# Down products of routed units in pairs, on two row halves of the array

**Trace summary.** How to read it: one execution, slowest core, us unless ns; L and a number is a source line. 1 busy time by engine, 2 the same in 40 slices (tenths; PEclk the granted TensorE clock), 3 DMA queues, 4 the chain that set the end, 5 groups by cost and what they waited for, 6 DMA issues and landing times.

```text
span 372.8 us, 9402 instructions
## 1 busy us (share of the span) xinstructions
PE 348.6 (93%) x3653; PEld 154.9 (42%) x3653; DVE 203.5 (55%) x511; ACT 233.8 (63%) x399; POOL 8.3 (2%) x25
## 2 busy tenths in 40 slices
PE   7989999779999999999998999879979999999994
PEld 7445555423222222222236647634433443354331
DVE  8899998964243234223355874775423543633341
ACT  3789999988999999999995673510312222132210
POOL 3500000000000000000000000000000000000000
PEclk9999999869999999999999999998989999999997
DMA  7612200000000000000006999940956899999920
GB/s 250 236 58 81 92 0 0 2 0 2 3 3 0 0 0 0 0 0 0 0 4 217 362 330 357 322 157 9 323 178 203 289 332 352 350 342 343 336 54 28
DMA packets 18110, 52.32 MB, mean 140 GB/s; under 512 B 1216, under 2 KB 4768, under 8 KB 18080
## 3 DMA queue, kind: packets, MB, share of 16 engines
q1 hardware_dynamic: 18080, 51.91, 42.1%
HBM read 72.19 MB, written 0.26 MB: 194 GB/s over the span
## 4 chain that ended last, share of the span: by engine, by line
PE 71%; DVE 19%; ACT 4%; issue 3%; DMA 2%; SPq 1%; ACTq 0%; DVEq 0%
PE proj L549 18%; PE scores L540 12%; PE proj L801 11%; PE turn L839 9%; PE av L854 4%; PE scores L749 3%; DVE arena L1143 3%; DVE arena L1151 2%; PE scores L816 2%; DVE rs_h L1131 2%; DVE rs_y L1137 2%; PE scores L495 2%; DMA arena<-ctxT_dram 2%; PE scores L626 2%; DVE arena L1167 2%
## 5 line engine op out<-in xcount | busy, mean ns | idle before, releaser
L981 ACT ACTIVATE arena<-scores 128x1024 f32<-128x1024 f32 x128 | 118.3, 1246 | 3.5 <-PE scores L540 3.5
L549 PE MATMUL proj<-arena 128*18 128x256 f32 x1024 | 81.4, 391 | 0.3 <-ACT arena L981 0.3
L540 PE MATMUL scores<-arena 64*128 64x256 f16 x512 | 51.3, 280 | 2.9 <-ACT arena L981 2.1
L472 PE MATMUL proj<-arena 128*128 128x512 f16 x192 | 45.7, 379 | 0.0
L1266 DVE TENSOR_SCALAR arena<-proj 128x256 f32 (+1 forms) x16 | 6.8, 425 | 67.9 <-PE proj L549 67.9
L801 PE MATMUL proj<-arena 128*32 128x352 f32 x448 | 41.1, 486 | 1.9 <-issue 1.9
L1059 ACT ACTIVATE arena<-turn 128x256 f16<-128x256 f32 x28 | 10.7, 383 | 47.1 <-PE turn L839 47.1
L540 PEld LDWEIGHTS scores<-arena 64*128 64x128 f16 x512 | 15.0, 95 | 59.1 <-ACT arena L981 49.3
L839 PE MATMUL turn<-arena 128*32 128x256 f32 (+1 forms) x448 | 33.7, 390 | 0.0
L1379 DVE COPY arena<-scores 128x256 f32<-128x256 f32 x32 | 13.6, 424 | 30.3 <-PE scores L817 30.3
L549 PEld LDWEIGHTS proj<-arena 128*18 128x18 f32 x1024 | 17.2, 96 | 28.4 <-issue 27.3
(11 more groups left out here) (235 smaller groups left out, 465.4 us busy)
## 6 DMA issues: line engine op xcount, KB each, us to landing
arena<-moe_w_dram SPq DMA_DIRECT2D x16, 1920.0 KB, 11.8
arena<-moe_w_dram SPq DMA_DIRECT2D x48, 608.0 KB
arena<-ctxT_dram SPq DMA_DIRECT2D x8, 512.0 KB, 4.1
arena<-moe_w_dram SPq DMA_DIRECT2D x16, 192.0 KB, 13.8
arena<-shared_w_dram SPq DMA_DIRECT2D x1, 960.0 KB, 5.1
arena<-wkv_dram SPq DMA_DIRECT2D x1, 512.0 KB, 3.5
wqk_sb<-wqk_dram SPq DMA_DIRECT2D x1, 512.0 KB, 7.2
xres<-x_dram SPq DMA_DIRECT2D x1, 256.0 KB, 2.7
```

Source lines behind the costliest of these rows:

```text
L472: last = nc.tensor.matmul(pj[c % 2][:, :], ctx_hl[:, slot, ch, at:at + P], wkv_hl[:, wh, kt, :], start=(kt == 0 and n == 0), stop=(kt == K ...
L540: last = nc.tensor.matmul(sc[cp % 2][:, at:at + 256], k_stage[rows, slot, c * P:(c + 1) * P], q_stage[rows, slot, 0:256], start=True, stop ...
L549: last = nc.tensor.matmul(pj[slot][32 * j:32 * j + 2 * VW, 0:2 * P], v_stage[:, slot, 2 * cp + half, two * 2 * VW:(two + 1) * 2 * VW], pro ...
L981: nc.scalar.activation(probs[:, cp % 4, :], sc[cp % 2][:, :], ACT.Exp, scale=XD ** -0.5 / QK_UP ** 2).then_inc(probs_ready, 1)
```

**Starting point.**

- time, median of 3 runs: 378.39 us (378.14 to 380.28)
- the profiled execution: its own time, its span: 375.36 us, 372.8 us
- mean granted TensorE clock: 0.971
- busy: TensorE, its weight loads: 348.6 us (93%), 154.9 us (42%)
- busy: ScalarE, VectorE: 233.8 us (63%), 203.5 us (55%)
- chain that ended last: PE 71%, DVE 19%, ACT 4%, issue 3%, DMA 2%
- bytes by DMA: 52.32 MB

**Computes.**

```python
# E = 64 experts, TOPK = 6, FFN = 176, x: (256 tokens, 256)
scores = softmax(x @ gate_w.T)
topk_w, topk_ids = top_k(scores, 6); topk_w /= sum(topk_w)
comb = zeros(256, 64); comb[t, topk_ids] += topk_w
gu = einsum('th,efh->tef', x, w_gate_up); g, u = gu[..., :176], gu[..., 176:]
act = silu(g) * u * comb[:, :, None]
routed = einsum('tef,ehf->th', act, w_down)
shared = (silu(sg) * su) @ ws_down.T          # two shared experts, 352 wide
return x + routed + shared
```

**Modification.**

`down` is split. `shared_down` does a shared unit as before. `down_pair` does two routed units at once: first the 128-row halves of both, then their 48-row halves alternately, the first unit's on array rows 0 to 47, the second's on rows 64 to 111. The results go into two banks. For this the second unit's low down weights are loaded into partitions 64 to 111, its activations are turned so that they land there, and `actT` has four slots instead of two. `xgT` goes from four slots to three, and the turned picks go through `sc[0]` instead of `sc[1]`. The order of TensorE, ScalarE and VectorE is written by pairs: both splits of a pair stand behind `down_pair`, and the up product of the first routed unit stands ahead of `spread_weights(0, 2)`.

```diff
+XG_SLOTS = 3
+SIDE = 64
+def side_of(unit):
+    return SIDE * (ROUTED.index(unit) % 2)
...
+        def down_bank(k):
+            return (turn_bank[:, 0:D], sc[1][:, 512:512 + D])[(k - SHARED) % 2]
...
             def turn_places():
                 pe.wait_ge(comb_ready, 1)
-                pe.wait_ge(pick_taken, 1)
...
             def gather(n):
-                    pe.wait_ge(xg_ready, n)
+                    pe.wait_ge(pick_taken, n)
...
             def turn_picks(n):
-                if n == 1:
-                    pe.wait_ge(places_taken, 1)
-                if n > 0:
-                    pe.wait_ge(pick_taken, n)
-                dst = sc[1][:, 512:1024].bitcast(F16)
+                pe.wait_ge(xg_ready, n + 1)
+                dst = sc[0][:, 0:512].bitcast(F16)
...
-                nc.tensor.transpose(sc[1][0:FLO, P:2 * P], act_sb[k % 4][:, P:FFN], ident[:, :]).then_inc(act_turned, 1)
+                side = SIDE if k >= SHARED and (k - SHARED) % 2 else 0
+                nc.tensor.transpose(sc[1][0:side + FLO, P:2 * P], act_sb[k % 4][:, P - side:FFN],
+                                    ident[:, :]).then_inc(act_turned, 1)
...
+            def down_pair(p):
+                pair = [SHARED + 2 * p, SHARED + 2 * p + 1]
+                pe.wait_ge(act_taken, pair[1] + 1)
+                if p == 0:
+                    pe.wait_ge(more_split, 1)
                 else:
...
+                    pe.wait_ge(y_split, 2 * p)
+                for k in pair:
+                    slot, _ = ring_of(k)
+                    for j in range(QUAD):
+                        nc.tensor.matmul(down_bank(k)[j * SLOT:(j + 1) * SLOT, :],
+                                         actT[:, k % 4, j * SLOT:(j + 1) * SLOT], ring_w[slot][:, j, UP_W:EXP_W],
+                                         start=True, stop=False, tile_position=(0, j * SLOT), skip_group_check=True)
+                for j in range(QUAD):
+                    for k, side in zip(pair, (0, SIDE)):
+                        slot, _ = ring_of(k)
+                        last = nc.tensor.matmul(down_bank(k)[j * SLOT:(j + 1) * SLOT, :],
+                                                actT[side:side + FLO, k % 4, P + j * SLOT:P + (j + 1) * SLOT],
+                                                ring_d[slot][side:side + FLO, j, :], start=False, stop=True,
+                                                tile_position=(side, j * SLOT), skip_group_check=True)
+                        if j == QUAD - 1:
+                            last.then_inc(down_done, 1)
...
-            for k in range(SHARED, len(STEPS) + 3):
-                if k in PREPS:
-                    gather(PREPS[k])
-                    turn_picks(PREPS[k])
-                    spread_weights(PREPS[k], k - 1)
-                    quads += 1
-                step_of(k, quads)
+            for p in range(PAIR_COUNT + 2):
+                a, b = SHARED + 2 * p, SHARED + 2 * p + 1
+                if a in PREPS:
+                    quads += prepare(a)
+                if p < PAIR_COUNT and p > 0:
+                    up(a)
+                if a in PREPS:
+                    turn_picks(PREPS[a])
+                if p <= PAIR_COUNT:
+                    turn_act(a - 1, quads)
+                if p == 0:
+                    shared_down(2)
+                if p >= 2:
+                    put(a - 4)
+                if b in PREPS:
+                    quads += prepare(b)
+                if p < PAIR_COUNT:
+                    up(b)
+                if p == 0:
+                    shared_down(3)
+                    turn_picks(0)
+                if b in PREPS:
+                    turn_picks(PREPS[b])
+                if p >= 2:
+                    put(b - 4)
+                if p < PAIR_COUNT:
+                    turn_act(a, quads)
+                if 1 <= p <= PAIR_COUNT:
+                    down_pair(p - 1)
```

More of the change, by code:

```diff
@@ L87, in prep_step @@
     return min(steps_of(QUADS[n])) - 2
+PAIR_COUNT = len(ROUTED) // 2
+def side_of(unit):
+    return SIDE * (ROUTED.index(unit) % 2)
+assert all(side_of(("more", _u)) == 0 for _u in range(MORE_UNITS))
 PREPS = {prep_step(_n): _n for _n in range(1, len(QUADS))}
@@ L235, in perceiver @@
         ring_w = [a.rearrange("p (j n) -> p j n", j=QUAD)[:, :, 0:EXP_W] for a in ring_at]
-        ring_d = [a.rearrange("p (j n) -> p j n", j=QUAD)[0:FLO, :, EXP_W:EXP_W + D] for a in ring_at]
+        ring_d = [a.rearrange("p (j n) -> p j n", j=QUAD)[:, :, EXP_W:EXP_W + D] for a in ring_at]
         ring_all = [a.rearrange("p (j n) -> p j n", j=QUAD) for a in ring_at]
@@ L250, in perceiver @@
         room = carve(arena[:, 0:SCRATCH])
-        xgT = room(4 * KT * QUAD * P).rearrange("p (s k n) -> p s k n", s=4, k=KT)
+        xgT = room(XG_SLOTS * KT * QUAD * P).rearrange("p (s k n) -> p s k n", s=XG_SLOTS, k=KT)
         pick_out = room(4 * QUAD * P).bitcast(F16).rearrange("p (s u b n) -> p s u b n", s=4, u=QUAD, b=B)
@@ L257, in perceiver @@
         act_sb = [room(FFN), room(FFN), bv_sb[:, 0:FFN], bout_sb[:, 0:FFN]]
-        actT = room(2 * 2 * P).rearrange("p (s n) -> p s n", s=2)
+        actT = room(4 * 2 * P).rearrange("p (s n) -> p s n", s=4)
         less_top = sb("less_top", [P, B * SH])
@@ L360, in _, with load @@
                     load_ctx(slot, 2 * i + 2 + slot)
-            def load(slot, into, src_w):
+            def load(slot, into, src_w, side=0):
                 sp.dma_start(ring_w[slot][:, into, :], src_w[:, :, 0:EXP_W].rearrange("e p n -> p e n")).then_inc(
                     moe_in[slot], 16)
-                sp.dma_start(ring_d[slot][:, into, :], src_w[:, 0:FLO, EXP_W:].rearrange("e p n -> p e n")).then_inc(
+                sp.dma_start(ring_d[slot][side:side + FLO, into, :], src_w[:, 0:FLO, EXP_W:].rearrange("e p n -> p e n")).then_inc(
                     moe_in[slot], 16)
@@ L384, in _ @@
                 elif kind == "first":
-                    load(ring_slot(unit), slice(0, QUAD), moe_w[u * QUAD:(u + 1) * QUAD, :, :])
+                    load(ring_slot(unit), slice(0, QUAD), moe_w[u * QUAD:(u + 1) * QUAD, :, :], side_of(unit))
                 else:
@@ L801, in up @@
                             last = nc.tensor.matmul(up_bank(k)[j * SLOT:(j + 1) * SLOT, 0:2 * FFN],
-                                                    xgT[:, n % 4, kt, at:at + SLOT],
+                                                    xgT[:, n % XG_SLOTS, kt, at:at + SLOT],
                                                     ring_w[slot][:, j, kt * 2 * FFN:(kt + 1) * 2 * FFN],
@@ L816, in turn_act @@
                 nc.tensor.transpose(sc[1][:, 0:P], act_sb[k % 4][:, 0:P], ident[:, :])
-                nc.tensor.transpose(sc[1][0:FLO, P:2 * P], act_sb[k % 4][:, P:FFN], ident[:, :]).then_inc(act_turned, 1)
-            def down(k):
-                kind, u = STEPS[k]
+                side = SIDE if k >= SHARED and (k - SHARED) % 2 else 0
+                nc.tensor.transpose(sc[1][0:side + FLO, P:2 * P], act_sb[k % 4][:, P - side:FFN],
+                                    ident[:, :]).then_inc(act_turned, 1)
@@ L821, in down, with shared_down @@
+            def shared_down(k):
+                u = STEPS[k][1]
                 pe.wait_ge(act_taken, k + 1)
                 slot, _ = ring_of(k)
[L823 to L828, removed]
-                else:
[L830 to L842, removed]
@@ L843, in down @@
-                last.then_inc(down_done, 1)
+                to = av[:, u // 2 * D:(u // 2 + 1) * D]
+                nc.tensor.matmul(to, actT[:, k, 0:P], ring_w[slot][:, u % 2, UP_W:EXP_W],
+                                 start=(u == 0), stop=False, skip_group_check=True)
+                nc.tensor.matmul(to, actT[0:FLO, k, P:2 * P], ring_d[slot][0:FLO, u % 2, :],
+                                 start=False, stop=False, skip_group_check=True).then_inc(down_done, 1)
+            def down_pair(p):
[3 more added lines that the diff above has]
+                    pe.wait_ge(more_split, 1)
+                else:
+                    pe.wait_ge(y_split, 2 * p)
[14 more added lines that the diff above has]
+                            last.then_inc(down_done, 1)
@@ L857, in put @@
                 last.then_inc(put_back, 1)
[L859 to L867, removed]
             up(0)
@@ L875, in _ @@
             gather(0)
-            turn_picks(0)
             route_more()
             turn_act(1)
-            down(0)
+            shared_down(0)
+            up(SHARED)
             spread_weights(0, 2)
             turn_places()
-            down(1)
+            shared_down(1)
             turn_act(2, 1)
@@ L885, in _, with prepare @@
             quads = 1
-            for k in range(SHARED, len(STEPS) + 3):
-                if k in PREPS:
-                    gather(PREPS[k])
-                    turn_picks(PREPS[k])
-                    spread_weights(PREPS[k], k - 1)
-                    quads += 1
-                step_of(k, quads)
+            def prepare(k):
```

(57 more changed lines are left out.)

**Effect.** The edit cost 2.2% of the run time.

| | before | after |
|---|---|---|
| time, median of 4 runs each | 378.26 us | 384.51 us (382.68 to 385.91) |
| ratio of the runs after to those before | | 1.022, 95% interval 1.017 to 1.027 |
| the profiled execution: its time, its span | 375.36 us, 372.8 us | 385.91 us, 383.4 us |
| mean granted TensorE clock | 0.971 | 0.969 |
| TensorE busy | 348.6 us (93%) | 339.7 us (89%) |

The kernel is slower, by 6.25 us in the medians. The spans of the two profiled executions lie 10.6 us apart, as before's (375.36 us) is faster than all four runs of the table (375.96 to 380.28) and after's is the slowest of its four; of this, 0.94 us arose ahead of the part that the change touches (the last layer norm starts at 235.05 us before and at 235.99 us after).

A forecast was written before the change was run, and what follows sets the result against it. The full stream of weights was taken to bound the end: last up product still near 359 us, TensorE's gain becoming waits, tail about 0.6 us shorter. Sum -0.4 us, so 378.0 us, range 374.5 to 382.5.

The forecast's parts named there:

- the stream of weights starts about 2.5 us later: Large weight loads, filling the DMA engines from 291 us on: claimed to start about 2.5 us later, not shortenable by TensorE.
- TensorE saves 0.4 to 0.5 us a pair by the row halves, 6 to 7 us in all: Routed down products: 48-row halves of two units overlap, saving 0.4 to 0.5 us a pair, 6 to 7 over 14 pairs.
- The up product drawn forward hides 1.5 us: First routed up product, moved into TensorE's wait for the router: claimed it may hide another 1.5 us.
- The first down products come at 268.3 us and the next up product near 275, 2.9 us late: Start of routed part: down product at about 268.3 us, not 264.8; load 6.4 us; next up product near 275, not 272.4.
- The end can't follow TensorE: Last up product: claimed to stay near 359 us, TensorE's 5 us or so of gain after 275 becoming waits for weights.
- The tail is 0.6 us shorter: Stretch behind the last up product: claimed to be about 0.6 us shorter.
- The case named against it, 383 us: Counter-case: waits lower TensorE's clock and coarser slot freeing leaves stream gaps, giving 383 us; slower by over 1%: 0.25.

**Why the prediction was wrong.**

The prediction was 378.0 us, no change within 1%: TensorE's saving would turn into waits for weights, as the full stream of weights can't be shortened by TensorE and starts a little later. Measured were 384.51 us against 378.26, a ratio of 1.022. The mechanism was right; the size of the delay was not. The step that failed is the term "the stream of weights starts about 2.5 us later": its first large load went out 10.0 us later, and the load that the end follows, into the ring slot of step 12, 13.2 us later.

The main cause. A ring slot is refilled when its unit's down product is done. Paired, the down products of steps 4 to 7 are done later, the refills go out later, TensorE stands 8.37 instead of 1.92 us before step 8, and all later releases move with it until the DMA engines are full. With only those four down products made one by one again, and all twelve other pairs kept, the kernel took 373.29 us where the kernel before took 375.85 (ratio 0.993 instead of 1.022).

Step by step:

- **TensorE saves 0.4 to 0.5 us a pair by the row halves, 6 to 7 us in all.** The row halves side by side save 0.40 us in the timeline (2.00 against 1.60 us a pair) and 0.33 in the time (366.19 against 370.09 us for twelve pairs, with half of the later large loads left out so that nothing hides it). What I had not seen is that the order by pairs saves another 0.28 us a pair, 2.28 to 2.00. Wider transposes were put at 0.03 us; the chain shows 0.11 to 0.12 us for a transpose of either width.
- **The up product drawn forward hides 1.5 us.** It gave more, and most of it was lost again. The second routed up product starts at 254.75 instead of 256.67 us in a trace that runs 0.94 us late, 2.9 us earlier; 1.2 us of that is the clock, as the first one took 2.58 us before, behind TensorE's waits for the router, and 1.39 after. But the next two preparations now wait 0.65 and 1.52 us for VectorE, until the turned picks are out of `sc[0]`. The prediction had no term for these waits.
- **The first down products come at 268.3 us and the next up product near 275, 2.9 us late.** The prediction's own terms, 268.3 and 6.4 us, give 274.7, which is 2.3 us late and not 2.9. The down products were done at 270.27 us. The 6.4 us that the load had taken before count from its issue, and SyncE issues 1.3 us after the release (270.27 to 271.56 us; before 264.8 to 266.05). The load itself took 7.1 us. Step 8 started at 278.64 us, 6.2 us late, 0.9 of it from ahead of the change.
- **The stream starts 2.5 us later.** This is the step that failed, in size. I carried the delay of step 8 forward less TensorE's saving, as if only the first pair were released late. But each pair is. Steps 6 and 7 were done only at 287.25 us, behind two up products at half speed, where the down product of step 6 had been done at 277.36. Step 12 was done with step 13 at 312.56 us, behind the preparations and up products of steps 14 and 15, where it had been done at 299.39. Most of this is inherited from steps 4 to 7: with these done one by one again, the load into step 12's slot goes out at 301.76 us and not at 313.59. But it stands 31.0 us behind the start of step 8 even then, and 28.0 before, which is what the new order and the later pairs cost at this point. The clock adds to it: TensorE stood from 270.3 to 278.6 us and fell to 1.2 GHz, and the two up products behind took 2.58 and 2.21 us; before, behind the 1.92 us wait, they took 2.34 and 1.32, so that 1.13 us of this is new. I had also taken the first large load for the point that the end hangs on. With two of the four conditional loads of each more unit left out, which move nothing, it went out 8 us earlier, and the kernel was no faster (386.71 us, ratio 1.029), as the next loads still waited for their slots.
- **The end can't follow TensorE.** Right. From the load into step 12's slot it is 55.64 us to the last up product, against 58.56 us before: 2.9 us are won back there, the rest of TensorE's saving stands in waits for weights. With half of the later large loads left out these waits vanish and the kernel takes 375.04 us, ratio 0.997.
- **The tail is 0.6 us shorter.** It was not: 14.17 us from the start of the last up product against 13.86, as that up product itself ran partly at the lower clock (2.07 us). In the six other kernels with pairs, where it ran at full clock, the tail was 12.4 to 13.3 us.
- **The case named against it, 383 us.** It was the better forecast, and both its conditions came: the granted clock was 0.50 from 275 to 280 us, and the stream had gaps (DMA share 0.40 from 280 to 285 and 0.17 from 285 to 290 us, before 0.83 and 0.49). The prediction gave a result slower by over 1% a chance of 0.25.

The account of the two spans: 13.2 us late at the load into step 12's slot (0.94 of them from ahead of the change), less 2.9, and 0.3 in the tail, makes 10.6 us.

**What to carry to other kernels.**

Batching two units to save time on a busy engine also batches their releases. Where loads are issued on those releases, follow each one until the slot's next use, and not the first one only: ring depth less the added delay must still cover the load. Here the answer was to leave unpaired the few units whose slots are needed first. And a delay before a stretch in which the DMA engines are full is paid nearly in whole (13.2 us, of which 2.9 came back), while work saved in that stretch is worth little.

**What the runs showed of the hardware.**

- Products of 48 rows on two row halves, in 32-column tiles and f32, ran side by side: eight products of both units in 0.60 us against 1.00 us in turn.
- A group of four f32 products of 256 columns took 0.43 us behind a group in tiles of the same size, and 0.57 us behind a change between 128 and 48 rows (tiles of 128x32 and 64x32): the weight loads of a group start 0.24 us after those of the group ahead without a change (316.70 and 316.94 us), and 0.57 us with one (320.21 and 320.78 us, before). An up product, whose halves share a bank, shows no such stop. So the change of tile size costs about 0.14 us here; no run changed it alone.
- SyncE needs 1.0 to 1.4 us from one conditional load of a tile to the next, also behind those that are skipped (about 1.05 us). It is the same in the first twenty (271.56, 272.92, 274.24, 275.30 us) and later on (313.59, 314.93, 315.98, 317.01 us).
